# A two-layer transformer block on one Trainium2 core: gate and up halves signalled separately in the MX feed-forward stage, its first group prepared in the stage ahead, and float16 operands in place of a float32 tensor in layer 0

## The edit

- The object `Quantised` holds the tensors of the last stage and lives through the grouped attention as well. There, between its units, DVE takes statistics of finished tiles, POOL the deviations, ACT normalises z of the first two groups, and DVE and POOL quantise z of group 0 and begin that of group 1. In the last two units PE transposes z and the gate and up weights into the attention's PSUM buffers, and ACT copies them out.
- In the last stage, gate and up have a semaphore each (`gates`, `ups`). Gate of the next tile waits only for Silu of this one, and is issued between the transposes of the hidden row and the down product. The normalisation of z is done by ACT instead of DVE.
- The scores of the grouped attention go from four matmuls of 64 x 64 (contraction x output rows) per unit to two of 128 x 128. Each sequence's queries take their own 64 rows of a z that is padded with zeros, so z is transposed in four pieces per tile instead of two, ACT writes z in two instructions per tile instead of one, and `kbd`, which POOL builds, has half the columns.
- In layer 0 the attention writes the mix as float16 high (ACT, from PSUM) and low (DVE, PSUM less high); the feed stage's own splitting on ACT, POOL and DVE goes.

```diff
-                    mixT = first.sb("mixT", [P, NT, 2, C, P])
+                    mixT = [first.sb("mixT_" + n, [P, NT, 2, C, P], F16) for n in ("high", "low")]
...
+                with Scope(nc, top) as end:
+                    quantised = Quantised(end, quant_w)
+                    if 4 in parts:
+                        layer1_grouped(nc, top, T, X, ctx, K, att, quantised)
+                    if 5 in parts:
+                        layer1_quantised(nc, top, X, K, quantised, tiles(out), stored, att)
...
+class Quantised:
...
+    def deviations(self, pool, stats, n, some, rstds):
+        r, c = self.rstd, self.cst
+        pool.wait_ge(stats, n)
+        power(pool, r[:, 0, some], self.mv[:, some, 1], c[:, 1, some], c[:, 0, some])
+        pool.tensor_tensor(r[:, 1, some], self.mv[:, some, 0], c[:, 2, some], ALU.mult)
+        pool.drain()
+        pool.tensor_tensor(r[:, 1, some], r[:, 1, some], r[:, 0, some], ALU.mult).then_inc(rstds, 1)
+    def norm_tile(self, act, Xt, t):
+        j = t % TG
+        return act.activation(self.val[:, 0, j * D:(j + 1) * D], Xt[:, t, :], ACT.Identity,
+                              scale=self.rstd[:, 0, t:t + 1], bias=self.rstd[:, 1, t:t + 1])
+    def find_scale(self, dve, p):
+        sc_, inv = self.scale[:, p, 0, :], self.scale[:, p, 1, :]
+        dve.tensor_reduce(sc_, blocks_of(self.val[:, p, :]), AX.X, ALU.max, apply_absolute_value=True)
+        dve.drain()
+        dve.tensor_scalar(sc_.bitcast(I32), sc_.bitcast(I32), EXP_BITS, None, ALU.bitwise_and)
+        dve.drain()
+        dve.tensor_scalar(sc_, sc_, 16.0, 2.0 ** -120, ALU.mult, ALU.max)
+        dve.drain()
+        dve.tensor_scalar(inv.bitcast(I32), sc_.bitcast(I32), -1.0, float(254 << 23), ALU.mult, ALU.add).then_inc(self.scales, 1)
+    def relative(self, pool, n, p):
+        pool.wait_ge(self.scales, n)
+        pool.tensor_tensor(blocks_of(self.rel[:, p, :]), blocks_of(self.val[:, p, :]), wide_block(self.scale[:, p, 1, :]), ALU.mult).then_inc(self.rels, 1)
+    def round_off(self, dve, n, p, least):
+        dve.wait_ge(self.rels, n)
+        dve.scalar_tensor_tensor(self.q8[:, p, :], self.rel[:, p, :], self.LARGEST, least[:, 0:1].broadcast_to([P, MXI]),
+                                 ALU.min, ALU.max, saturate=False).then_inc(self.rounded, 1)
+    def restore(self, pool, n, p):
+        pool.wait_ge(self.rounded, n)
+        return pool.tensor_tensor(blocks_of(self.quant[:, p, :]), blocks_of(self.q8[:, p, :]), wide_block(self.scale[:, p, 0, :]), ALU.mult)
+    def turn_z(self, nc, ps, ident_b):
+        for c in range(C):
+            for j in range(TG):
+                i = nc.tensor.transpose(ps[:, c * GT + j * P:c * GT + (j + 1) * P], self.quant[:, 0, j * D + c * P:j * D + (c + 1) * P], ident_b)
+        i.then_inc(self.zTs, 1)
+    def turn_weight(self, nc, ps, n, k, ident_b, wturned):
+        for m in range(MXI // P):
+            a = m * D + k * P if n < 2 else k * MXI + m * P
+            i = nc.tensor.transpose(ps[:, m * P:(m + 1) * P], self.wq[:, n, a:a + P], ident_b)
+        i.then_inc(wturned, 1)
...
-                    pe.wait_ge(mixT_in, t + 1)
+                    if t:
+                        pe.wait_ge(mixT_low, t)
...
+                def mix_low(t):
+                    wide = lambda a: a[:, t, :, :, :].rearrange("p n c t -> p (n c t)")
+                    dve.wait_ge(mixT_in, t + 1)
+                    dve.tensor_tensor(wide(mixT[1]), probT_ps[:, 0, :], wide(mixT[0]), ALU.subtract).then_inc(mixT_low, 1)
...
+                    mix_low(t)
...
-                def split_mix(g):
-                    for n in (1, 0):
-                        pool.wait_ge(m_highs, 2 * g + 2 - n)
-                        pool.tensor_tensor(m_low[:, g % 2, :, n], group(mixT, g)[:, :, n], m_high[:, g % 2, :, n], ALU.subtract).then_inc(m_lows, 1)
...
-                                i = nc.tensor.matmul(ao_ps[:, j, :], (m_high, m_low)[a][:, g % 2, j, 0, c, :], w.wo[b][:, c, :], start=k == 0, stop=k == 3 * C - 1)
+                                i = nc.tensor.matmul(ao_ps[:, j, :], mixT[a][:, g * TG + j, 0, c, :], w.wo[b][:, c, :], start=k == 0, stop=k == 3 * C - 1)
...
-                def split_mix(g):
-                    if g >= 2:
-                        act.wait_ge(outs, g - 1)
-                    for n in (1, 0):
-                        act.activation(m_high[:, g % 2, :, n], group(mixT, g)[:, :, n], ACT.Copy).then_inc(m_highs, 1)
...
-        z = sc.sb("g1_z", [P, 2, D])
-        qT = sc.sb("g1_qT", [P, 2, C, P])
-        kT = sc.sb("g1_kT", [P, NT, P])
-        kbd = sc.sb("g1_kbd", [P, 2, 2, KVH, S])
+        z = sc.sb("g1_z", [P, 2, QG, 2, LAT])
+        qT = sc.sb("g1_qT", [P, 2, QG, P])
+        kT = sc.sb("g1_kT", [P, NT, S])
+        kbd = sc.sb("g1_kbd", [P, 2, KVH, S])
...
+                    if t == 4:
+                        qz.deviations(pool, late_stats, 3, slice(0, TG), late_rstds)
+                    if t == 8:
+                        qz.relative(pool, 1, 0)
+                        qz.deviations(pool, late_stats, 4, slice(TG, 2 * TG), late_rstds)
+                    if t == 10:
+                        qz.restore(pool, 1, 0).then_inc(qz.zq, 1)
+                    if t == 12:
+                        qz.relative(pool, 2, 0)
+                        qz.deviations(pool, late_stats, 5, slice(2 * TG, 3 * TG), late_rstds)
...
-                    for c in range(C):
-                        i = nc.tensor.transpose(turn_ps[:, c * P:(c + 1) * P], z[:, k % 2, c * P:(c + 1) * P], ident)
+                    for g in range(QG):
+                        i = nc.tensor.transpose(turn_ps[:, g * P:(g + 1) * P], z[:, k % 2, g, :, :].rearrange("p b l -> p (b l)"), ident)
...
-                    for b in range(2):
-                        half = slice(b * S, (b + 1) * S)
-                        for r in range(2):
-                            rows = slice(r * LAT, (r + 1) * LAT)
-                            i = nc.tensor.matmul(score_ps[half, u % 2, r, :], qT[rows, u // 2 % 2, u % 2, half],
-                                                 kbd[rows, u // 2 % 2, b, :, :].rearrange("p h k -> p (h k)"), start=True, stop=True, skip_group_check=True)
+                    for g in range(2):
+                        i = nc.tensor.matmul(score_ps[:, u % 2, g, :], qT[:, u // 2 % 2, u % 2 * 2 + g, :],
+                                             kbd[:, u // 2 % 2, :, :].rearrange("p h k -> p (h k)"), start=True, stop=True)
...
+                        if last and u == UN - 2:
+                            pe.wait_ge(qz.zq, 1)
+                            qz.turn_z(nc, turn_b, K["ident_b"])
+                        if last and u >= UN - 2:
+                            pe.wait_ge(shifted, at(it, UN, UN + u - (UN - 2)))
+                            qz.turn_weight(nc, score_b[:, u % 2, 0, :], 0, u % 2, K["ident_b"], wturned)
                         mix_values(it, u)
+                    if last:
+                        for k in range(2):
+                            qz.turn_weight(nc, score_b[:, k, 1, :], 1, k, K["ident_b"], wturned)
...
-                    act.activation(z[:, t % 2, :].rearrange("p (g h d) -> p g h d", g=QG, d=GD), Xt[:, t, :].rearrange("p (h g d) -> p g h d", g=QG, d=GD),
-                                   ACT.Identity, scale=rstd[:, 0, t:t + 1], bias=rstd[:, 1, t:t + 1]).then_inc(zready, 1)
+                    for b in range(2):
+                        half = slice(b * S, (b + 1) * S)
+                        i = act.activation(z[half, t % 2, :, b, :].rearrange("p g (h d) -> p g h d", d=GD),
+                                           Xt[half, t, :].rearrange("p (h g d) -> p g h d", g=QG, d=GD),
+                                           ACT.Identity, scale=rstd[half, 0, t:t + 1], bias=rstd[half, 1, t:t + 1])
+                    i.then_inc(zready, 1)
 
                 def q_in(it, k, first=False):
                     act.wait_ge(zturned, count(it, PT, k))
                     if not first:
                         act.wait_ge(scores, at(it, UN, 2 * k - 3))
-                    act.activation(qT[:, k % 2, :, :], turn_ps[:, 0:D].rearrange("p (c t) -> p c t", c=C), ACT.Copy).then_inc(qT_in, 1)
+                    act.activation(qT[:, k % 2, :, :], turn_ps[:, :].rearrange("p (g t) -> p g t", g=QG), ACT.Copy).then_inc(qT_in, 1)
...
+                        if it == 3 or it == 5:
+                            g = it // 2 - 1
+                            if u == 0:
+                                act.wait_ge(late_rstds, g + 3)
+                                if g:
+                                    act.wait_ge(qz.rels, 1)
+                            i = qz.norm_tile(act, Xt, g * TG + u)
+                            if u == TG - 1:
+                                i.then_inc(qz.normed, 1)
+                        if last and u == UN - 2:
+                            act.wait_ge(qz.zTs, 1)
```

(164 more changed lines are left out.)

190 lines of the change are left out of this document (71 added, 119 removed).

## The program it belongs to

```python
def _L1_xattn_ref(q, k, v):      # 32 query heads, 8 key heads, head size 8, v = k
    qh = q.reshape(b, s, KVH, G, D).transpose(0, 2, 3, 1, 4)
    ...
    scores = jnp.einsum('bkgsd,bktd->bkgst', qh, kh) * scale
    attn = jax.nn.softmax(scores, axis=-1) / DROPOUT
    out = jnp.einsum('bkgst,bktd->bkgsd', attn, vh)
    ...

def _L1_ffn_ref(x, w_gate, w_up, w_down):
    ...
    def _quantize_mx(x, ebits, mfrac, emax_elem, max_norm):   # blocks of 32
        amax = jnp.max(jnp.abs(xb), axis=-1, keepdims=True)
        sexp = jnp.floor(jnp.log2(jnp.where(amax == 0, 1.0, amax))) - emax_elem
        ...
        q = _quantize_elem(xb / scale, ebits, mfrac, max_norm) * scale
    def _mx_linear(x, w):
        return jnp.einsum('bsh,oh->bso', _q_act(x), _q_w(w))
    gate = _mx_linear(x, w_gate)          # 256 -> 1024
    up = _mx_linear(x, w_up)              # 256 -> 1024
    inter = jax.nn.silu(gate) * up
    return _mx_linear(inter, w_down)      # 1024 -> 256
...
x = x + _L0_attn_ref(_layernorm(x), ...)
...
x = x + _L1_xattn_ref(_layernorm(x, axis=-1), ctx_512, ctx_512)
x = x + _L1_ffn_ref(_layernorm(x, axis=-1), L1_ffn_w_gate, L1_ffn_w_up, L1_ffn_w_down)
```

## Baseline

| | before |
|---|---|
| median of 3 runs | 1424.43 us (1421.41 to 1429.71) |
| profiled execution, its own time | 1422.25 us |
| its span in the trace | 1420.4 us |
| PE busy | 1199.4 us (84%) |
| DVE busy | 882.4 us (62%) |
| ACT busy | 593.9 us (42%) |
| POOL busy | 491.1 us (35%) |

### Its profile

The page is one execution under the profiler, slowest core; times in us unless marked ns, Lnnn a source line. Parts: engine busy times, 40 slices in busy tenths (PEclk is TensorE's granted clock), DMA queues, the critical chain, the costliest instruction groups (busy, mean ns, idle before and its releaser), DMA issues. The chain is left out here.

```text
span 1420.4 us, 24485 instructions
## 1 busy us (share of the span) xinstructions
PE 1199.4 (84%) x9272; PEld 765.9 (54%) x9272; DVE 882.4 (62%) x1684; ACT 593.9 (42%) x1077; POOL 491.1 (35%) x443
## 2 busy tenths in 40 slices
PE   4688877899987899869999999999789688884666
PEld 2455554565554677636566566656456455552333
DVE  2677764524523476646776676665679756656874
ACT  2477765434422466523323333232123355543333
POOL 4666551232122000012323232233256632213774
PEclk8799986999999899969999999999889978885898
DMA  4112000000001022252212222222000000000000
GB/s 137 34 37 63 1 1 1 1 1 1 1 1 34 24 79 69 68 179 69 68 61 66 70 68 61 69 67 74 8 1 1 1 2 1 2 2 1 15 15 30
DMA packets 53207, 52.72 MB, mean 37 GB/s; under 512 B 26778, under 2 KB 38884, under 8 KB 53092
## 3 DMA queue, kind: packets, MB, share of 16 engines
q1 hardware_dynamic: 52344, 50.90, 11.7%
q10 hardware_dynamic: 748, 0.26, 0.1%
HBM read 48.79 MB, written 2.36 MB: 36 GB/s over the span
## 5 line engine op out<-in xcount | busy, mean ns | idle before, releaser
L1765 POOL TENSOR_TENSOR moe_h_low<-moe_hid,moe_h_high 128x512 f16<-128x512 f32 x96 | 111.9, 1165 | 283.3 <-ACT moe_h_high L1892 283.3
L1892 ACT ACTIVATE moe_h_high<-moe_hid 128x512 f16<-128x512 f32 x96 | 60.6, 632 | 240.5 <-DVE moe_hid L1972 240.5
L1968 DVE SCALAR_TENSOR_TENSOR moe_tmp<-moe_slot_ps,moe_sg 128x512 f32<-128x512 f32 x96 | 66.1, 689 | 96.1 <-ACT moe_sg L1887 49.3
L1796 PE MATMUL moe_slot_ps<-moe_z_high,w_high 128*128 128x512 f16 x384 | 114.7, 380 | 0.7 <-DVE moe_tmp L1968 0.7
L1796 PE MATMUL moe_slot_ps<-moe_z_high,w_low 128*128 128x512 f16 x384 | 114.7, 380 | 0.0
L1796 PE MATMUL moe_slot_ps<-moe_z_low,w_high 128*128 128x512 f16 x384 | 114.5, 380 | 0.0
L1805 PE MATMUL moe_out_ps<-w_high,moe_h_high 128*128 128x256 f16 x384 | 104.7, 273 | 1.0 <-POOL moe_h_low L1765 1.0
L1805 PE MATMUL moe_out_ps<-w_high,moe_h_low 128*128 128x256 f16 x384 | 104.7, 273 | 0.0
L1805 PE MATMUL moe_out_ps<-w_low,moe_h_high 128*128 128x256 f16 x384 | 104.7, 273 | 0.0
L336 POOL TENSOR_TENSOR rr<-rr,cst 128x32 f32<-128x32 f32 x16 | 87.2, 5450 | 2.6 <-issue 0.5
L1972 DVE TENSOR_TENSOR moe_hid<-moe_tmp,moe_spread 128x512 f32<-128x512 f32 x96 | 66.5, 692 | 16.6 <-issue 9.2
(11 more groups left out here) (368 smaller groups left out, 3040.6 us busy)
## 6 DMA issues: line engine op xcount, KB each, us to landing
moe_spread<-moe_routes SPq DMA_DIRECT2D x64, 192.0 KB, 2.7
moe_spread<-moe_routes SPq DMA_DIRECT2D x64, 128.0 KB, 2.8
moe_spread<-moe_routes SPq DMA_DIRECT2D x64, 64.0 KB, 2.6
x_up_raw<-in_L_ffn_w_dram SPq DMA_DIRECT2D x16, 192.0 KB, 2.8
x_up_raw<-in_L_ffn_v_dram SPq DMA_DIRECT2D x16, 192.0 KB, 3.4
x_down_raw<-in_L_ffn_w_dram SPq DMA_DIRECT2D x8, 384.0 KB, 3.3
X<-in_x_dram SPq DMA_DIRECT2D x4, 512.0 KB, 9.3
feed_raw<-in_L_attn_mem_w_dram SPq DMA_DIRECT2D x4, 512.0 KB, 6.5
```

What stands on the lines that cost most here:

```text
L1765: pool.tensor_tensor(h_low[:, b, :], hid[:, b, :], h_high[:, b, :], ALU.subtract).then_inc(lows, 1)
L1796: i = nc.tensor.matmul(slot_ps[:, b, x, :], ws[:, c, x, chunk_at(n)], zs[:, it % 2, c, :], start=k == 0, stop=k == 3 * C - 1)
L1892: act.activation(h_high[:, n % 2, :], hid[:, n % 2, :], ACT.Copy).then_inc(highs, 1)
L1968: dve.scalar_tensor_tensor(tmp[:, b, :], slot_ps[:, b, 1, :], H_SCALE / W_SCALE, sg[:, b, :], ALU.mult, ALU.mult).then_inc(taken, 1)
```

## A guess before measuring

Bounds: the last stage's serial prologue, then DVE with idle that Silu ends; in the attention a PE, DVE and ACT loop. Terms -19 - 16 + 16 + 4 = -15 us gave 1409 us, 8 times in 10 between 1392 and 1427.

## Timing with the edit

Change in run time: -2.7%.

The changed kernel takes 1386.68 us (median of 4 runs, 1386.02 to 1387.12) against 1425.41 us: ratio 0.9727, 95% interval 0.9698 to 0.9757, 38.7 us less.

The account below looks back on a forecast made before the run.

Parts of the forecast that it names:

- What the moved opening takes off: Last stage's start to first hidden product, 27.7 us: moving it into the attention, less what stays, takes off 19 us.
- What the attention pays: Grouped attention: dense scores 13 us and doubled z transposes 8 us, counted as 16 for both; DVE's work between units adds 4.
- DVE's extra work in the attention: Grouped attention: DVE's extra reductions and roundings between units cost 4 us.
- The rest of the last stage: Steady part: ACT's normalisation (7.6 us off DVE's path) and separate signals (half of DVE's 16.8 us idle) save 16 us.
- Layer 0 at zero: Layer 0: DVE's subtraction per tile costs about what the feed stage's opening saves, so 0 us.
- The way to end slower: Attention's loop takes lengthened steps every unit; last stage stays held by PE at lowered clock, saving only 5: 1442 us.

## Afterwards

### Why the prediction was wrong

The main cause of the 38.7 us has two parts of about equal size, and one thing that kept them from being paid for in the attention. The serial opening of the last stage was moved under the grouped attention: from the stage's start to the first hidden product 3.4 us instead of 21.8. Gate and up got signals of their own, and ACT the normalisation: the rest of the stage takes 93.4 us instead of 112.1. And the attention into which the opening moved, and which got dearer scores, became only 2.2 us longer, where 20 had been set down: that is the step of the prediction that failed, and most of what lies between the 15 us that were forecast and the 38.7 that came. With the opening put back alone, the kernel took 1406.3 us instead of 1386.7, its opening 24.2 us and the rest of the stage 93.5. With gate and up in one piece and z on DVE the rest took 108.2 us; the separate signals brought that to 95.7, and ACT's normalisation to 93.4.

**What the moved opening takes off: the size right, by two errors that cancelled.** The prediction took off 19 us, starting from 27.7 us up to a product that was the second tile's. The opening was 21.8 us and is 3.4, so 18.4 went. Against that the prediction had left 5.6 us for gate, up and Silu with its table, and 3 us for a longer end of the attention; both were too much. The opening was taken 5.9 us too long and what stays of it 5.3 us too long, so that the right size is luck. The attention's tail, with five ACT copies more, and their transposes, took 11 us instead of 12, at a clock of 1.00 and not 0.62. With the opening, and so these transposes, put back into the last stage, the tail took 12 us again, at 0.65.

**What the attention pays: the step that failed.** The prediction added 16 us for the dense scores and the doubled z transposes and 4 for DVE, 20 in all; the attention became 2.2 us longer (160.8 to about 163.0): 3.4 more to the first row maximum (11.3 instead of 7.9), 0.3 more from there to the last, and 1.4 less behind it. The price at full clock was read well: a pair of units took 8.0 us before and 8.9 after, 14 us for 16 pairs. What was mis-sized is the other side. The prediction named slack and a better clock as reasons for less, and for both together took only 5 of 21 us off: in the kernel before, the granted clock fell again and again in the attention from its full level (2.4 GHz) to the lower one (1.2 GHz), 0.85 on average, a pair with such a fall took 9.65 us, and the mean pair 8.92. With 128 x 128 scores it was 0.98; with them and without the new work between the units the mean pair took 8.73 us, so that nothing of the 16 us was left to pay. With the 64 x 64 scores put back in the changed kernel it was 0.83 again, and the kernel took 1389.7 us, which is not told apart from the 1386.7 with the dense ones (ratios to the kernel before 0.9730 and 0.9727, each known to 0.003). So the dense scores are free within that, but they are no cause of the gain either: the rest of the last stage took 93.3 us without them and 93.4 with them. That run takes back the z transposes with the scores, so which of the two the clock follows is not shown.

The Trainium skill, page "TensorE: Matmul & The Clock Gate", section "What's actually happening", puts the rule so: "the default state is throttled, and activity releases the throttle." By that rule the trace agrees: the clock was 0.57 in an opening in which PE was busy 9.7 of 24.2 us, and 1.00 in the attention's tail, where PE now has the transposes to do (busy 7.7 of 11 us).

**DVE's extra work in the attention: about right.** With the preparation out of the attention, and the dense scores kept, the 32 row maxima ran over 136.9 us (1134.4 to 1271.3), with it over 141.2 (1132.4 to 1273.6): 4.3 us for statistics, two searches for the scale and one rounding; 4 had been put down. Three other kernels with this very attention took 139.5, 142.9 and 142.9 us, so the work costs 3 to 6 us. In the whole attention only 1 us of it is seen (162.2 us without, about 163 with), as the start and the tail of the attention without it ran at a lower clock.

**The rest of the last stage: the sum nearly right, its make-up not.** 16 us were forecast, 18.7 came. The prediction gave half to the separate signals, by way of DVE's 16.8 us of idle before the product, and half to ACT's normalisation. Measured one at a time, the signals and the order that they allow are worth 12.5 us (108.2 to 95.7), and ACT's normalisation 2.3 us on top (4.0 from the first product to the last, 5.2 by the medians). Of the three groups that the prediction took from DVE here, one had been normalised in the opening before; the other two had 7.3 us of DVE. The last 3.9 us, from 112.1 to 108.2, came while the opening and the attention were as in the changed kernel, and the clock 0.92 instead of 0.85. What went is a loop in which PE and ACT wait for each other in turn: gate and up, Silu, the copy of the output, the copy of the hidden row, the down product, and again gate and up. It took 5.6 us per tile where the clock was 1.00 and 7.3 where it was 0.77; with the separate signals a tile takes 4.4. With gate and up in one piece and ACT's normalisation kept, the rest of the stage took 114.7 us instead of 108.2 (the kernel 1413.6), but not because the normalisation stands in that loop: 5.8 of these 6.5 us are in two tiles and the stage's end, where neither engine normalises and the clock was lower. The prediction saw DVE as the fullest engine and let the signals take half of its 16.8 us of idle; in the changed kernel 3.6 us of it are left, and the chain is DVE's own. Two tiles of it in the chain of waits (start us, us, what; the product is the part that is called DVEq L2947):

```profile
1295.60 1.13 DVEq L2947
1296.73 0.09 issue
1296.82 1.22 DVE q_scale L362
...
1298.80 1.21 DVE q_q L376
1300.01 1.13 DVEq L2947
1301.14 0.09 issue
1301.23 1.22 DVE q_scale L362
```

A tile takes 4.4 us there, product, reduction, three small operations and rounding, with no wait for another engine.

**Layer 0 at zero: right in the profiled sum, for another reason.** The prediction set DVE's extra subtraction per tile against the opening that the feed stage loses. But the subtraction costs nothing that shows, and the end of layer 0 came 5.9 us earlier. The cross attention behind it, unchanged, took 161.7 us instead of 155.7, at a granted clock of 0.86 instead of 0.92. With the float16 mix alone in the kernel before, its cross attention took 161.7 us too, but by the medians the whole kernel took 0.24% less (0.05 to 0.43%), so some of it may stay. Of the 5.9 us themselves that mix alone gave 3.6 (454.5 to 450.9). Why the clock is lower there after an earlier start was not tried.

**The way to end slower** that the prediction named (the lengthened steps paid in every unit, the last stage held by PE, 1442 us) did not happen: the steps are paid once a pair, and the last stage is held by DVE.

**What stays open.** With parts put back in the last stage alone, the attention ahead of it, not edited, ran between 162 and 167 us. So of the 27 us that the one-piece gate and up cost in total, only the 23 in the last stage are traced to it, and the share of the lower clock in these (0.85 instead of 0.94) has no cause shown.

### What to carry to other kernels

A serial opening of a stage, in which every engine waits for another, can be run between the units of the stage ahead for nearly nothing, if its pieces are placed where each engine idles (here the attention became 2.2 us longer and the opening 18.4 shorter); it also helps that the moved work fills TensorE's gap at the seam, where the clock was 1.00 with it and 0.62 to 0.65 without. When DVE is the fullest engine and still idles, follow the chain of waits for two tiles: here it was an in-order queue of ACT, in which a copy that PE needed stood behind an operation that PE had to feed, and a signal for each half together with the new order took that apart. Price a denser matmul at the clock that it will get, not at the one of the trace before.

### What the runs showed of the hardware

- Four 64 x 64 float32 matmuls of 512 columns took 1.09 us at full clock, two of 128 x 128 took 1.88. Timeline of the kernel before, then of the changed one:

```profile
1227.88 1.09 PE L2458 MATMUL g_score_ps<-g_kbd,g_qT 64*64 64x512 f32 x8
```

```profile
1233.87 1.88 PE L2533 MATMUL g_score_ps<-g_kbd,g_qT 128*128 128x512 f32 x4
```

The Trainium skill, page "TensorEngine Tiling (Array Packing)", section "Key Properties", says that tiles of the divided array can run matmuls in parallel. By that the small form should be the faster one, and the trace agrees, by a factor of 1.7.

- The cheaper form, with the z transposes that go with it, left a lower granted clock: 0.85 and 0.83 in the two kernels with 64 x 64 scores, at 119.2 us of busy PE in 144 and 121.5 in 147; 0.98 in the changed kernel, at 127.7 in 145. The gain of the smaller matmuls and the loss of clock cancel out to within about 2 us over 32 units (attention of 165.1 and 163.0 us in the two forms). PE's busy share alone does not tell the clock: the last stage of the changed kernel, behind its opening, was at 0.94 with PE busy in 67.9 of 93.4 us, a smaller share than in the attention at 0.85.
- The same code in the cross attention took 155.7 us in one kernel and 161.7 in two others, at 0.92 and 0.86 of the clock, after a start 3.6 and 5.9 us earlier. That is the size of a small forecast gain, and it came from a stage that no edit touched.
